# When GpSimd sends the dispatched rows of the first mixture of experts to their slots

## Chip, core and metric

The kernel runs on one core of a Trainium2 chip. The metric is the device time of one execution in microseconds (us), of which three runs are given. Its engines are TensorE (PE), VectorE (DVE), ScalarE (ACT), GpSimd (POOL) and SyncE (SP); each runs its own instruction list in order, and semaphores tie the lists together.

## What is computed

The input x has 4 sequences of 1024 tokens with 128 features. Four residual layers follow each other:

```python
x = x + scan(layernorm(x))        # a state-space scan over time
x = x + moe(layernorm(x))         # mixture of 8 experts, the first of two
x = x + longconv(layernorm(x))    # a gated convolution per sequence
x = x + moe(layernorm(x))         # the same mixture again
```

and the mixture is, with N = 4096 tokens, E = 8 experts and a capacity C = N / E = 512:

```python
probs = softmax(x @ Wr + br);  gate = max(probs);  idx = argmax(probs)
mask = one_hot(idx);  pos = (cumsum(mask, axis=0) * mask)
mask = mask * (pos < C)           # tokens past an expert's capacity are dropped
combine = gate * mask * one_hot(pos, C)
expert_in = einsum('nd,nec->ecd', x, combine)
h = relu(expert_in @ W1 + b1);  eo = h @ W2 + b2
out = einsum('ecd,nec->nd', eo, combine)
```

The position of a token in its expert is a running count over all tokens before it, so sequence 3 can be placed only after sequences 0, 1 and 2 are counted.

## The kernel before

**Data.** x stays in SBUF as 32 tiles of 128 tokens, 8 tiles for each sequence. A row is 132 numbers wide: 128 features and four columns with the token's number, factor, shift and gate. A "sequence" b below is what the change's words call a row of the batch; the four are 0 to 3.

**First mixture.** Sequence 0 isn't dispatched. All its tokens go through all 8 experts in a dense form (class Dense, 16 steps of TensorE: two halves of 512 tokens, 8 experts each, lines 1539, 1542 and 1550), with masks that leave each token its own expert. Sequences 1 to 3 are dispatched: for each, VectorE takes the statistics (lines 938, 941), `choose` finds the expert (lines 1017 to 1036), TensorE counts (lines 1052 to 1056, in bank 0), and `place` (line 1060) works out for each token the row of an HBM table `slots`, ending with the put at line 1086, which raises the semaphore `placed`. GpSimd's `scatter(n)` (line 1088) waits for `placed` to reach n + 1 and then issues 8 indirect DMAs (line 1092), one for each tile of 128 tokens; each writes 128 rows of 528 bytes to `slots`.

**From slots to experts.** SyncE (`Experts.sync`, line 1182) waits until all scatters of sequences 1, 2 and 3 have landed and then loads the 512 slots of one expert at a time (line 1190), four of them ahead of use; behind the fourth stand the convolution filter's taps, and later the replies. VectorE (`Experts.vector`, line 1354) scales the rows of the first experts (line 1365), prepares the kept part (line 1377) and, between the first kept part and the first reply, finishes the second half of the dense part (line 1475). TensorE turns and multiplies (lines 1228 to 1271), ScalarE takes the results from PSUM, VectorE makes the replies (line 1391).

**Orders.** All lists are written out by hand in `mixtures_and_conv`. TensorE: the counts of sequences 0 to 3 between dense steps, with the count of sequence 3 ahead of steps 4 to 15; then `turn_back` of the second half (lines 1568, 1572), the experts, and then the convolution. VectorE: statistics, choose and place of sequences 0 to 3; the filter; the dense finish of the first half (line 1475); first statistics of the convolution for sequence 0; the experts. ScalarE has the relus of the dense steps (line 1508) with the routing's parts between them. GpSimd, after the scan, has the list that the change touches: the scatters, the two memsets of `conv.clear` (lines 1645, 1646; the filter's first matmul on TensorE needs them), then the gathers of sequences 1 to 3 (line 1215), which wait for all replies of all experts to be stored, and the work of the convolution. The wait on `x_added` stands for the scan's last result.

**Second mixture.** The same parts over again after the convolution, with sequences 0 to 3 scattered and only half of sequence 3 dense. There the scatters are not changed.

Of the kernel before, what the change touches and what calls it, by code (L numbers as in the profile page):

```python
# [25 lines left out]
BATCH, SEQ, D = 4, 1024, 128  # L26
# [53 lines left out]
CREDIT = 2 * GROUPS  # L80
# [52 lines left out]
def need(eng, sem, count):  # L133

    eng.wait_ge(sem, count + CREDIT)
# [1283 lines left out]
class Dense:  # L1419
# [124 lines left out]
    def second(self, pe, s):  # L1544
        h, e = divmod(s, EXPERTS)
        pe.wait_ge(self.passed, self.s0 + s + 1 + CREDIT)
        if e == 0 and self.SUM[h] in self.TURN:

            pe.wait_ge(self.turned, self.k + h + 1 + CREDIT)
        pe.matmul(bank(self.ps, self.SUM[h]), self.m["w2"][:, e, :], self.hidden[:, s % 2, :], start=e == 0, stop=e == EXPERTS - 1).then_inc(self.added, 1)  # L1550
# [320 lines left out]
def mixtures_and_conv(plan, ps, m, t):  # L1871
# [5 lines left out]
    router = Router(plan, ps, m, tr)  # L1877
# [7 lines left out]
    @plan.on("sync")  # L1885
    def _(sp):
        load_weights(sp, m, t)
        conv.load(sp)
        for b in range(BATCH):
            need(sp, m["x_added"], 2 * b + 2)  # L1890
            store_rows(sp, m, 0, b)
        experts.sync(sp, 0, conv.filter_sync)
        experts.keep_last(sp)
        for b in range(BATCH):
            need(sp, conv.x_done, b + 1)
            store_rows(sp, m, 1, b)
        experts.sync(sp, 1)
        need(sp, late.done, 3)
        store_last(sp, m)
        sp.wait_ge(m["stored"][1], 16 * BATCH)  # L1900
        sp.wait_ge(m["last_stored"], 16)
        sp.wait_ge(experts.sent, experts.all_sent)
# [255 lines left out]
    @plan.on("gpsimd")  # L2158
    def _(pool):
        pool.wait_ge(m["prepared"], PREPARED)  # L2160
        router.scatter(pool, 1)
        need(pool, m["x_added"], 2 * BATCH)
        conv.clear(pool)
        router.scatter(pool, 2)
        router.scatter(pool, 3)

        for b in (1, 2):
            experts.gather(pool, b, 0)
            experts.gather(pool, b, 1)
        conv.bias(pool, 0)  # L2170
        experts.gather(pool, 3, 0)
        experts.gather(pool, 3, 1)
        conv.bias(pool, 1)
        conv.product(pool, 1)
        conv.bias(pool, 2)
        conv.bias(pool, 3)
        conv.product(pool, 2)
        router.scatter(pool, second(0))
        conv.product(pool, 3)
        for b in range(1, BATCH):  # L2180
            router.scatter(pool, second(b))
        experts.send(pool)
# [25 lines left out]
```

## Time and profile before

| | us |
|---|---|
| median of 3 runs | 458.99 |
| lowest, highest | 456.33, 459.06 |
| span of the profiled execution | 493.5 |
| TensorE busy in it | 372.6 |
| VectorE busy | 341.5 |
| ScalarE busy | 240.5 |
| GpSimd busy | 285.0 |

The span of the profiled execution is longer than the time of the runs. All times of the views below are us from that span's start. In the timelines, a line has the start, the length, the engine, the line of the kernel, the operation, what it writes and reads with shapes, how many instructions are merged in it, and in brackets how long the engine stood idle before it and who released it. The busy time of an indirect DMA on GpSimd is the time in which its descriptors are made, not that of the transfer. "remote" and "another core or an unknown queue" mark a wait whose releaser the profile doesn't know. PEclk is the granted clock of TensorE as a share of 2.4 GHz.

### The profile page before, as it was taken

The page shows a single profiled execution, that of the slowest core. Times are in us where ns is not written, and L with a number is a line of the kernel's source. Part 1 is how long each engine was busy: PE and PEld are TensorE (multiplying, and loading weights), DVE is VectorE, ACT ScalarE, POOL GpSimd, SP SyncE. Part 2 cuts the span into 40 slices and gives each one's busy share as a digit, 9 for nine tenths or more (in the row PEclk, how much of TensorE's full clock was granted, in tenths as well). Part 3 has the DMA queues.
Part 4 walks back from the last instruction along what each step waited for, and adds up shares of the span by engine and source line. Part 5 has one row for each costly group of instructions (what it writes and reads, how often), then busy time and mean ns, then how long its engine had stood idle before and what let it go on. Part 6 is the DMA issues. An engine that isn't in the chain of part 4 may idle for free.

```text
span 493.5 us, 5720 instructions
## 1 busy us (share of the span) xinstructions
PE 372.6 (75%) x1686; PEld 187.6 (38%) x1686; DVE 341.5 (69%) x770; ACT 240.5 (49%) x396; POOL 285.0 (58%) x196
## 2 busy tenths in 40 slices
PE   4889753676886977888439988885899878598692
PEld 3334310312412412424214355444566766244341
DVE  4898899999999999986220366763569855145341
ACT  2787835256556556626032338633687211336440
POOL 2142369699999999943724000178536665316764
PEclk9999955698788788799959999996789896579996
DMA  7114240872100100100302114211201121122201
GB/s 209 21 73 130 55 127 0 292 266 76 44 0 2 42 1 1 42 0 18 99 22 87 51 40 135 86 53 43 76 1 44 44 82 60 40 93 94 61 14 31
DMA packets 28555, 32.78 MB, mean 66 GB/s; under 512 B 5213, under 2 KB 20593, under 8 KB 28524
## 3 DMA queue, kind: packets, MB, share of 16 engines
q1 hardware_dynamic: 24268, 25.40, 16.6%
q0 software_dynamic: 3456, 6.31, 4.2%
q10 hardware_dynamic: 800, 0.71, 0.5%
q8 instruction: 14, 0.23, 0.2%
q14 instruction: 17, 0.14, 0.1%
HBM read 13.91 MB, written 19.38 MB: 67 GB/s over the span
## 4 chain that ended last, share of the span: by engine, by line
PE 37%; DVE 24%; issue 17%; ACT 9%; another core or an unknown queue 7%; POOL 3%; DVEq 2%; ACTq 1%; DMA 0%
DVE states L706 15%; PE ps L1539 5%; PE ps L1550 4%; PE ps L1758 3%; POOL states L851 2%; PE ps L1271 2%; PE ps L1003 2%; ACT scaled L1319 2%; PE ps L1859 2%; PE ps L1118 2%; PE ps L1542 2%; PE ps L1262 1%; PE ps L151 1%; PE ps L1844 1%
## 5 line engine op out<-in xcount | busy, mean ns | idle before, releaser
L851 POOL TENSOR_TENSOR states<-states,c_rows 128x1024 f32<-128x1024 f32 x60 | 143.5, 2427 | 18.9 <-DVE states L706 18.6
L706 DVE TENSOR_TENSOR_SCAN states<-ps,inp 128x1024 f32<-128x1024 f32 x64 | 140.5, 2259 | 0.2 <-issue 0.2
L700 ACT ACTIVATE ps<-ps,bias_p,scale_p 128x1024 f32<-128x1024 f32 x64 | 75.0, 1177 | 66.0 <-PE ps L694 65.9
L1092 POOL DMA_INDIRECT slots<-x,put x52 | 50.7, 975 | 49.1 <-DVE put L1086 35.2
L694 PE MATMUL ps<-stack,sel 96*128 96x512 bf16 x128 | 47.7, 466 | 40.2 <-DVE states L706 40.0
L1215 POOL DMA_INDIRECT x<-answers,put x24 | 23.6, 984 | 58.9 <-DMA answers<-reply 52.0
L1414 POOL DMA_INDIRECT out<-reply,home x32 | 31.8, 993 | 27.1 <-DVE reply L1391 19.1
L1391 DVE SCALAR_TENSOR_TENSOR reply<-ps,rows,kept 128x128 f32<-128x128 f32 x64 | 18.6, 344 | 30.7 <-PE ps L1271 19.4
L694 PEld LDWEIGHTS ps<-stack,sel 96*128 96x128 bf16 x128 | 9.1, 104 | 77.7 <-DVE states L706 71.3
L1508 ACT ACTIVATE d_hidden<-ps,b 128x512 f32<-128x512 f32 x24 | 16.4, 685 | 42.7 <-PE ps L1542 35.7
L728 PE MATMUL ps<-states,red 128*32 128x512 f32 x256 | 36.7, 679 | 0.2 <-POOL states L851 0.2
L1539 PE MATMUL ps<-d_rows_t,w 128*128 128x512 f32 x48 | 29.6, 704 | 2.9 <-ACT d_hot_t L1501 1.4
L1550 PE MATMUL ps<-d_hidden,w 128*128 128x512 f32 x48 | 28.4, 678 | 1.7 <-ACT d_hidden L1508 1.7
L1785 DVE SCALAR_TENSOR_TENSOR c_s<-c_u,c_w_tap,c_s 128x1024 f32<-128x1024 f32 (+1 forms) x20 | 20.5, 1066 | 4.3 <-ACT c_s L1775 3.9
L1271 PE MATMUL ps<-w,hidden 128*128 128x128 f32 x112 | 17.1, 299 | 8.2 <-ACT hidden L1333 7.8
L938 DVE BATCH_NORM_STATS2 stats<-x 128x6 f32<-128x128 f32 x96 | 19.8, 279 | 3.7 <-DMA x<-answers,put 2.4
L1271 PEld LDWEIGHTS ps<-w,hidden 128*128 128x128 f32 x112 | 14.4, 201 | 13.3 <-ACT hidden L1333 12.8
L151 PE MATMUL ps<-ones 128*128 128x512 bf16 x63 | 17.7, 426 | 1.5 <-issue 0.9
L1377 DVE SCALAR_TENSOR_TENSOR kept<-b,rows 128x128 f32<-128x128 f32 x64 | 18.1, 345 | 0.6
L1859 PE MATMUL ps<-c_w_out,c_z 128*128 128x128 f32 x64 | 12.8, 381 | 7.6 <-DVE c_z L1854 5.7
L293 POOL TENSOR_TENSOR in_rstd<-in_spread,neg_half 128x4 f32<-128x4 f32 x8 | 8.2, 1029 | 17.6 <-DVE in_spread L439 17.6
L289 POOL TENSOR_TENSOR rest<-states,part 128x1024 f32<-128x1024 f32 x4 | 8.7, 2167 | 16.5 <-ACT part L361 16.4
(199 smaller groups left out, 700.2 us busy)
## 6 DMA issues: line engine op xcount, KB each, us to landing
slots<-zero SPq DMA_DIRECT2D x8, 528.0 KB
rows<-slots SPq DMA_DIRECT2D x16, 264.0 KB
steps<-part SPq DMA_DIRECT2D x4, 768.0 KB, 3.3
stack<-steps SPq DMA_DIRECT2D x12, 256.0 KB, 4.2
answers<-x SPq DMA_DIRECT2D x4, 512.0 KB, 3.2
answers<-reply SPq DMA_DIRECT2D x8, 256.0 KB, 2.5
x<-in_x SPq DMA_DIRECT2D x3, 512.0 KB, 6.6
out<-x SPq DMA_DIRECT2D x3, 512.0 KB
```

Source lines behind the costliest of these rows:

```text
L694: last = pe.matmul(bank(ps, slot(b, u) + q), sel[0:PARTS * QUARTER, (g % QG) * P:(g % QG + 1) * P], stack[:, g // QG, bass.ds(b * SEQ + q ...
L700: act.activation(bank(ps, slot(b, u), 2), bank(ps, slot(b, u), 2), ACT.Exp, scale=m["scale_p"][:, group(u):group(u) + 1], bias=m["bias_p"] ...
L706: dve.tensor_tensor_scan(h[:, u * SEQ:(u + 1) * SEQ], bank(ps, slot(b, u), 2), inp[:, b * SEQ:(b + 1) * SEQ], 0.0, ALU.mult, ALU.add).then ...
L728: last = pe.matmul(ps[c * QUARTER:(c + 1) * QUARTER, (6 + q) * HALF:(7 + q) * HALF], red[:, r * QUARTER:(r + 1) * QUARTER], h[:, (QUARTERS ...
L851: eng.tensor_tensor(h[:, u * SEQ:(u + 1) * SEQ], h[:, u * SEQ:(u + 1) * SEQ], c_rows[:, b * SEQ:(b + 1) * SEQ], ALU.mult).then_inc(done, 1)
L1092: pool.indirect_dma_start(out=m["slots"][n // BATCH], out_offset=bass.IndirectOffsetOnAxis(m["put"][:, b, i:i + 1], 0), in_=m["x"][:, b * ...
L1215: pool.indirect_dma_start(out=m["x"][:, b * BT + i, 0:D], out_offset=None, in_=m["answers"], in_offset=bass.IndirectOffsetOnAxis(m["put"][ ...
L1271: last = pe.matmul(ps[:, at + j * D:at + (j + 1) * D], m["hidden"][:, e % 2, j * P:(j + 1) * P], m["w2"][:, e, :], start=True, stop=True)
L1414: pool.indirect_dma_start(out=m["out"], out_offset=bass.IndirectOffsetOnAxis(m["home"][:, e, j:j + 1], 0), in_=m["reply"][:, e, j * D:(j + ...
L1539: pe.matmul(at, self.m["w1"][:, e, :], self.rows_t[:, half], start=True, stop=False)
L1550: pe.matmul(bank(self.ps, self.SUM[h]), self.m["w2"][:, e, :], self.hidden[:, s % 2, :], start=e == 0, stop=e == EXPERTS - 1).then_inc(sel ...
L1859: last = pe.matmul(self.ps[:, self.OUT * HALF + i * D:self.OUT * HALF + (i + 1) * D], self.z[:, b % 2, i * P:(i + 1) * P], self.w_out[:, : ...
```

## The change

GpSimd's list waits for the end of the scan and clears before any scatter. Then it waits until `placed` is 4 (sequence 3 placed; `CREDIT` is a constant that is added to all these counts), and then sends the scatters of sequences 1, 2 and 3 one after the other. Before, sequence 1 was scattered as soon as it was placed, and 2 and 3 each when they were placed. What is scattered, and where, is the same.

```diff
@@ -2158,9 +2158,10 @@
     @plan.on("gpsimd")
     def _(pool):
         pool.wait_ge(m["prepared"], PREPARED)
-        router.scatter(pool, 1)
         need(pool, m["x_added"], 2 * BATCH)
         conv.clear(pool)
+        pool.wait_ge(router.placed, BATCH + CREDIT)
+        router.scatter(pool, 1)
         router.scatter(pool, 2)
         router.scatter(pool, 3)
 
```

## Rows read from the trace of the kernel before

**Rows 1.** Timeline of GpSimd, 200 to 300 us: start, length, engine, line, operation, idle before.

```profile
228.91 1.19 POOL L1092 DMA_INDIRECT slots<-x,put  x1 [13.25 <-DVE put L1086]
...
239.25 0.96 POOL L1092 DMA_INDIRECT slots<-x,put  x1 [0.17 <-issue]
...
248.09 0.96 POOL L1092 DMA_INDIRECT slots<-x,put  x1 [0.30 <-issue]
257.30 0.96 POOL L1092 DMA_INDIRECT slots<-x,put  x1 [8.25 <-DVE put L1086]
...
266.13 0.96 POOL L1092 DMA_INDIRECT slots<-x,put  x1 [0.30 <-issue]
```

**Rows 2.** Timeline of SyncE, 215 to 350 us.

```profile
268.53 1.76 SPq L1190 DMA_DIRECT2D rows<-slots  x4
```

**Rows 3.** Timeline of VectorE, 215 to 350 us.

```profile
231.11 0.23 DVE L1017 TENSOR_TENSOR logit<-row_logit,rstd 128x64 f32<-128x64 f32 x1 [0.65 <-ACT rstd L949]
...
236.82 0.23 DVE L1071 TENSOR_TENSOR cum<-ps,onehot 128x64 f32<-128x64 f32 x1 [3.05 <-remote]
...
240.27 0.64 DVE L941 BATCH_NORM_AGGREGATE moments<-stats 128x2 f32<-128x6 f32 x8
252.83 0.22 DVE L1017 TENSOR_TENSOR logit<-row_logit,rstd 128x64 f32<-128x64 f32 x1 [11.91 <-ACT rstd L949]
...
256.86 0.17 DVE L1086 TENSOR_TENSOR put<-offset,const 128x8 int32<-128x8 f32 x1
...
282.20 1.11 DVE L1726 TENSOR_SCALAR c_xn<-x,moments,rstd 128x128 f32<-128x128 f32 x4 [0.64 <-ACT rstd L949]
283.23 2.13 DVE L1365 TENSOR_SCALAR scaled<-rows 128x128 f32<-128x128 f32 x8
285.28 1.13 DVE L1377 SCALAR_TENSOR_TENSOR kept<-b,rows 128x128 f32<-128x128 f32 x4
289.14 1.12 DVE L1475 SCALAR_TENSOR_TENSOR x<-ps,x 128x128 f32<-128x128 f32 x4 [2.73 <-PE ps L1572]
```

**Rows 4.** Timeline of TensorE, 240 to 350 us.

```profile
255.21 2.05 PE L1539 MATMUL ps<-d_rows_t,w 128*128 128x512 f32 x2
...
259.50 1.02 PE L1539 MATMUL ps<-d_rows_t,w 128*128 128x512 f32 x2
...
264.36 1.02 PE L1539 MATMUL ps<-d_rows_t,w 128*128 128x512 f32 x2
...
266.59 1.02 PE L1539 MATMUL ps<-d_rows_t,w 128*128 128x512 f32 x2
...
288.87 0.38 PE L1228 MATMUL ps<-const,scaled 128*128 128x128 f32 x2
```

**Rows 5.** Chain of waits over the whole span: start, length, what.

```profile
by line: issue 17.0%; DVE states L706 14.5%; another core or an unknown queue 7.0%; PE ps L1539 4.6%; PE ps L1550 4.2%; PE ps L1758 3.3%; POOL states L851 2.4%; PE ps L1271 2.3%; PE ps L1003 2.1%; ACT scaled L1319 2.0%; PE ps L1859 1.9%; PE
...
239.66 7.77 another core or an unknown queue
247.47 4.16 another core or an unknown queue
```

**Rows 6.** Groups by line, 240 to 252 us: busy, mean ns, idle before.

```profile
L1052 PE MATMUL ps<-onehot,ones 128*128 128x64 bf16 x24 | 1.9, 195 | 7.9 <-issue 7.9
```

**Rows 7.** Same view of DMA queues, 240 to 252 us: packets, MB, share.

```profile
q0 software_dynamic: 256, 0.54, 13.6%
```

**Rows 8.** Timeline of all engines, 418 to 446 us, second mixture.

```profile
427.89 0.95 POOL L1092 DMA_INDIRECT slots<-x,put  x1 [0.30 <-issue]
...
430.36 12.71 SPq L1190 DMA_DIRECT2D rows<-slots  x5
...
433.20 2.14 DVE L1365 TENSOR_SCALAR scaled<-rows 128x128 f32<-128x128 f32 x8 [8.99 <-DMA rows<-slots]
```

**Rows 9.** Windows: busy and count per engine, PEclk, DMA share, GB/s.

```profile
338.00:340.00 2.00, 0.20 (x1) 0.00 (x0) 0.00 (x0) 0.00 (x0) 1.68 (x3) 0.50 0.18 49
...
346.00:348.00 2.00, 2.00 (x7) 1.38 (x6) 1.05 (x1) 0.00 (x0) 1.69 (x2) 0.50 0.24 64
```

## Prediction

> **What bounds the kernel now.** I read the timelines of the stretch that the change touches, engine by engine, then the chain of waits, then the second mixture, which has the same hand-over at another time.
>
> GpSimd first. The scatters of sequences 1 and 2 stand back to back from 228.91 to 249.05 us, and those of sequence 3 start at 257.30, when VectorE has placed it (the put at line 1086 ends at 257.03), and end at 267.09 [rows 1, 3]. One scatter every (266.13 - 257.30) / 7 = 1.261 us. SyncE loads the first slots at 268.53, which is 1.44 us after the last scatter's end [rows 2]. VectorE scales the first expert's rows only at 283.23, and by then they have long arrived; TensorE takes them at 288.87, because it is busy with sequence 0's dense experts until then [rows 3, 4]. So TensorE's dense steps set the time here, and the scatters have slack.
>
> How much? After its two scale groups and one kept group (283.23 to 285.28 + 1.13 = 286.41, so 3.18 us) VectorE has the second dense finish, which waits for TensorE and starts at 289.14 [rows 3]. The first scale may therefore start at 289.14 - 3.18 = 285.96 without delaying anything. That is the deadline.
>
> Second reading: what part of this is the recording. The profiled execution spans 493.5 us and the runs have a median of 458.99, a difference of 34.5. In the chain of waits "another core or an unknown queue" has 7.0% of the span, 34.5 us [rows 5]; one core runs, so no other core can be meant. Its largest pair is 7.77 and 4.16 us at 239.66 to 251.6. There ScalarE and VectorE stand still though what they wait for is long done, and 24 tiny matmuls of 0.2 us that wait for nothing stand with 7.9 us of idle time between them [rows 6]. My reading: these stalls belong to the recorded execution, and the undisturbed one is without them. The equality of two sums is an inference; the rival below prices the opposite.
>
> **The undisturbed clock.** Without them sequence 3 is placed earlier. VectorE's idle 3.05 us before the cum at 236.82 goes (a "remote" wait too), and the 11.91 us before the logit at 252.83 shrink to the 0.65 that sequence 2 had at the same instruction [rows 3]: 3.05 + 11.26 = 14.31 us, so the placing ends at 257.03 - 14.31 = 242.72. The dense steps follow 14.31 earlier, and one more gain comes: the step begun at 255.21 took 4.29 us to the next (255.21 to 259.50), a later one 2.23 (264.36 to 266.59) [rows 4]; the slow one stands after the stall. 2.06 more, so TensorE is 16.37 us earlier from there on, and the deadline is 285.96 - 16.37 = 269.59.
>
> **The change, part by part.**
>
> *Scatters of sequence 1 and 2 delayed.* Nothing is removed: 24 scatters before, 24 after. After the change they run as one block that starts 0.27 us after the placing (as at 257.30) and lasts 23 x 1.261 + 0.96 = 29.97 us. Before, the two first sets lay under the scan's tail and the placing; of this cover only sequence 3's 8 remain where they were.
>
> *Undisturbed.* The block runs from 242.99 to 272.96. Before, sequence 3's scatters would queue behind the earlier ones, from 249.35 to 259.14 (7 x 1.261 + 0.96 long), so the scatters now end 13.8 us later. SyncE's wait then takes 1.44 us [rows 1, 2], and from the load's issue to VectorE's first scale the second mixture shows 433.20 - 430.36 = 2.84 us, where VectorE really waited for the load [rows 8]. The first scale starts at 272.96 + 1.44 + 2.84 = 277.24. The deadline was 269.59: **7.65 us late**. By the recorded clock, with its stalls left in place, the same sum is 257.30 + 29.97 + 4.28 = 291.55 against 285.96, 5.6 late; I take 7.65.
>
> *What is behind the late wait.* On VectorE: two scales, kept, then the second dense finish, whose count the second tile of TensorE's expert stage needs. On SyncE: the four loads and behind them the filter taps, needed only after all experts. TensorE and ScalarE stand. Every engine runs the experts before the convolution in a fixed order, and the gathers of sequences 1 to 3 wait for all replies, so the lateness reaches the end whole.
>
> *The clock.* TensorE would be quiet from 288.87 - 16.37 = 272.5 to about 277.5, 5 us. At 338 to 340 us, in such a quiet, the granted clock was 0.50 (the 1.2 GHz level of 2.4), and still at 346 to 348 with the engine busy [rows 9]. A pair of 512-column matmuls took 2.05 us in the stretch after the stall against 1.02 [rows 4]. The first two experts have four such pairs or equals: 0 to 4.1 us. Most hide behind VectorE, which is itself late there with scale, kept and finish in a row; I take 0.5.
>
> *The wait on x_added and conv.clear.* They move ahead of scatter 1; two memsets of about 0.1 us. What needs them, the filter's first matmul, stands behind the placing of sequence 3 in TensorE's order, so this costs nothing. The added wait on placed is what scatter(3) waits for anyway.
>
> *A lower and an upper bound of the scatter's price.* 0.96 us is the instruction, 0.30 the gap before it [rows 1]. Without the gaps the block is 24 x 0.30 = 7.2 us shorter: 0.45 late. The first one of the first block took 1.19 instead of 0.96.
>
> Beside the new block run four tensor_scalar instructions of VectorE (1.11 us at 282.20, some 266 undisturbed) [rows 3], none of which ran beside a scatter before. The Trainium skill, page "SBUF — State Buffer", section "Who interferes with whom", says that a VectorE tensor_scalar can enter a mode in which it holds the port that GpSimd needs for writing descriptors, and one fully blocks. This speaks against the change: by it the block ends up to 1.1 us later and the time would be 468.2. No row here shows the two together.
>
> *Sum.* 458.99 + 7.65 + 0.5 = 467.1; I forecast **467.0 us**, slower by 1.7%.
>
> **Rivals.**
>
> *Hidden: within 1%.* If the scatter follows the last one with less of the 0.30 us gap, lateness falls by 0.24 us for each 0.01 of it; at 0.45 late the time is 459.5. For it: the recorded execution may widen gaps. Against it: the gap is 0.30 in almost every scatter, in stretches with and without stalls. It decides when the lateness is under 4.1 us (1% is 4.6 us, about what a measurement of this kernel can tell from no change; 0.5 of it is the clock's).
>
> *The stalls are real: faster.* Then the scatters cause them: they begin while scatters are under way and end when the queue falls silent [rows 1, 5]. Between 240 and 252 us the only traffic is GpSimd's [rows 7]. With the scatters held back, the placing ends at 242.72 and the experts start at 277.24 instead of 285.96, 8.7 us earlier: 450.3. New stalls beside the new block hit the dense steps, but up to 7.65 us of them are hidden by the scatters; the gain is gone when they exceed 16.4. For it: stalls at 239 and 247, each with scatters. Against it: the two sums of 34.5.
> The Trainium skill, page "Runtime: NRT & Kernel Launch", section "Instruction fetch mechanics", has each engine fetch its instructions through a DMA queue of its own, mostly hidden. A starved fetch would be the mechanism, but this case's queue view has no instruction packet at all in 240 to 252 [rows 7].
>
> *Later still.* If TensorE stays at the low clock for both experts (4.1 us) the time is 458.99 + 7.65 + 4.1 = 470.7.
>
> **How the numbers follow.** Forecast (463.6 to 470) 0.60; hidden 0.20; stalls real 0.15; later still 0.05. The range leaves out the faster case and the tail: 456.5 to 471; the forecast's own is 463.6 to 470. Faster by over 1%: 0.15. Within 1%: 0.20. Slower by over 1%: 0.65.
>
> **What the new profile would show.** Right: GpSimd has 24 scatters in one block of 30 us at a 1.26 us spacing; the stall at 240 to 252 us is gone or moved; VectorE's first scale at line 1365 waits for the DMA of rows, with TensorE idle some microseconds after the second turn_back, and the first scale 4.3 us after the last scatter's end. Wrong: VectorE not waiting there; TensorE's dense steps stretched so that the load is again early; a profile span that shrinks by 10 us while the runs grow would show that the stalls were the recording's, and runs that shrink with it that they were real.

## The result

| | before | changed |
|---|---|---|
| median, us | 457.66 (4 runs) | 465.57 (4 runs) |
| lowest, highest | 455.2, 459.06 | 463.2, 467.38 |
| span of the profiled execution | 493.5 | 464.5 |
| TensorE, VectorE, ScalarE, GpSimd busy | 372.6, 341.5, 240.5, 285.0 | 365.7, 343.8, 240.8, 286.4 |

The changed kernel is slower: the ratio of its runs to those of before is 1.0194, with a 95% interval of 1.0162 to 1.0226, which is 8.9 us (7.4 to 10.3) on 457.66; the two medians of the table are 7.9 apart. The forecast was 467.0.

The two spans can't be compared with each other: the profiled execution of before was a disturbed one. For every later run the span is known too, and there the time is the span plus 1.7 to 1.9 us; by that rule the execution of 493.5 us was a single one of about 495. So the kernel before was profiled once more, as the first experiment below, and the rows of the changed kernel are read beside that one (span 454.9) wherever a duration matters.

**The changed kernel, engine by engine.** The page's first line and its part 4, the chain that ended last:

```profile
span 464.5 us, 5721 instructions
...
DVE 30%; PE 24%; issue 22%; POOL 11%; ACT 8%; DVEq 3%; DMA 1%; ACTq 1%; POOLq 0%
DVE states L706 17%; POOL x L1215 5%; POOL slots L1092 4%; PE ps L1539 3%; PE ps L1271 2%; ACT scaled L1319 2%; PE ps L1550 2%; PE ps L1262 2%; DVE c_s L1785 2%; PE ps L1255 1%; DVE stats L938 1%; ACT hidden L1333 1%; PE ps L560 1%; POOL ou
```

The scatters (line 1092) of the first mixture are in the chain now; in the kernel before they were not. "Another core or an unknown queue" is gone too, but that isn't the change's doing (e1 below). The timeline of GpSimd, which answers to [rows 1]:

```profile
234.90 0.11 POOL L1646 MEMSET c_u<- 128x8 f32 x1
244.01 1.19 POOL L1092 DMA_INDIRECT slots<-x,put  x1 [9.01 <-DVE put L1086]
245.50 0.96 POOL L1092 DMA_INDIRECT slots<-x,put  x1 [0.30 <-issue]
...
265.70 0.95 POOL L1092 DMA_INDIRECT slots<-x,put  x1 [0.30 <-issue]
266.96 0.96 POOL L1092 DMA_INDIRECT slots<-x,put  x1 [0.30 <-issue]
268.23 0.96 POOL L1092 DMA_INDIRECT slots<-x,put  x1 [0.31 <-issue]
...
273.28 0.96 POOL L1092 DMA_INDIRECT slots<-x,put  x1 [0.30 <-issue]
```

One block of 24 scatters from 244.01 to 274.24 us, 30.23 us long, the spacing (273.28 - 245.50) / 22 = 1.263. SyncE then, as in [rows 2]:

```profile
275.68 1.76 SPq L1190 DMA_DIRECT2D rows<-slots  x4
```

and VectorE, as in [rows 3]:

```profile
243.54 0.17 DVE L1086 TENSOR_TENSOR put<-offset,const 128x8 int32<-128x8 f32 x1
...
266.90 1.11 DVE L1726 TENSOR_SCALAR c_xn<-x,moments,rstd 128x128 f32<-128x128 f32 x4 [0.64 <-ACT rstd L949]
278.45 2.14 DVE L1365 TENSOR_SCALAR scaled<-rows 128x128 f32<-128x128 f32 x8 [10.43 <-issue]
280.50 1.13 DVE L1377 SCALAR_TENSOR_TENSOR kept<-b,rows 128x128 f32<-128x128 f32 x4
281.78 1.12 DVE L1475 SCALAR_TENSOR_TENSOR x<-ps,x 128x128 f32<-128x128 f32 x4
...
283.85 0.35 DVE L1391 SCALAR_TENSOR_TENSOR reply<-ps,rows,kept 128x128 f32<-128x128 f32 x1 [0.51 <-PE ps L1243]
```

VectorE stands 10.43 us before its first scale. The view names no releaser there ("issue"), but the scale is the instruction that waits for the first load, and it comes 2.77 us after SyncE issued that load. Behind it stand the kept group and the second dense finish, which now starts at 281.78 without idle time before it: it no longer waits for TensorE. The last row is the second reply. TensorE, as in [rows 4]:

```profile
272.57 1.16 PE L1572 MATMUL ps<-const,d_sum 128*128 128x128 f32 x8
279.05 0.66 PE L1228 MATMUL ps<-const,scaled 128*128 128x128 f32 x2 [5.32 <-DVE scaled L1365]
...
286.19 1.70 PE L1262 MATMUL ps<-rows_t,w 128*128 128x512 f32 x2 [0.25 <-ACT rows_t L1327]
...
308.35 0.60 PE L1118 MATMUL ps<-const,c_xn 128*128 128x128 f32 x4
```

Its dense part ends at 273.73, and it stands 5.32 us until VectorE has scaled the first tile. The last row is the convolution's first transposition, the end of the experts. And the windows, as in [rows 9]:

```profile
274.00:278.00 4.00, 0.00 (x0) 0.00 (x0) 0.00 (x0) 0.00 (x0) 0.24 (x1) 0.89 0.37 107
278.00:282.00 4.00, 2.77 (x11) 2.30 (x12) 3.41 (x13) 1.32 (x5) 0.00 (x0) 0.50 0.56 183
282.00:286.00 4.00, 3.48 (x15) 2.92 (x14) 1.97 (x8) 1.44 (x4) 0.00 (x0) 0.50 0.23 35
286.00:290.00 4.00, 3.03 (x14) 1.84 (x14) 2.73 (x10) 0.83 (x2) 0.00 (x0) 0.83 0.49 135
```

After the wait the granted clock is 0.50, the 1.2 GHz level, for the first expert, and back at 2.4 GHz within 286 to 290.

### The profile page after: what moved, and what is told of

Read it like the earlier page. It is cut to its first block, busy times and chain, and to the rows that moved or that the text cites. A ratio compares the mean times of both kernels' runs of the same rounds, so it can differ in the third digit from the quotient of the medians.

```text
span 464.5 us, 5721 instructions
## 1 busy us (share of the span) xinstructions
PE 365.7 (79%) x1686; PEld 181.4 (39%) x1686; DVE 343.8 (74%) x770; ACT 240.8 (52%) x396; POOL 286.4 (62%) x196
## 4 chain that ended last, share of the span: by engine, by line
DVE 30%; PE 24%; issue 22%; POOL 11%; ACT 8%; DVEq 3%; DMA 1%; ACTq 1%; POOLq 0%
DVE states L706 17%; POOL x L1215 5%; POOL slots L1092 4%; PE ps L1539 3%; PE ps L1271 2%; ACT scaled L1319 2%; PE ps L1550 2%; PE ps L1262 2%; DVE c_s L1785 2%; PE ps L1255 1%; DVE stats L938 1%; ACT hidden L1333 1%; PE ps L560 1%; POOL out L1414 1%; PE ps L728 1%
## 5 line engine op out<-in xcount | busy, mean ns | idle before, releaser
L1215 POOL DMA_INDIRECT x<-answers,put x24 | 24.6, 1025 | 45.1 <-DMA answers<-reply 38.2
L1785 DVE SCALAR_TENSOR_TENSOR c_s<-c_u,c_w_tap,c_s 128x1024 f32<-128x1024 f32 (+1 forms) x20 | 22.7, 1174 | 1.8 <-ACT c_s L1775 1.3
L1365 DVE TENSOR_SCALAR scaled<-rows 128x128 f32<-128x128 f32 x24 | 6.7, 348 | 20.8 <-issue 10.4
L151 PE MATMUL ps<-ones 128*128 128x512 bf16 x63 | 16.5, 403 | 1.8 <-POOL states L851 1.4
L1758 PE MATMUL ps<-c_xt,c_w_in 128*128 128x512 f32 x32 | 15.8, 616 | 2.3 <-ACT c_xt L1126 1.5
```

The lines of the kernel that those rows point to most:

```text
L1215: pool.indirect_dma_start(out=m["x"][:, b * BT + i, 0:D], out_offset=None, in_=m["answers"], in_offset=bass.IndirectOffsetOnAxis(m["put"][ ...
L1785: last = dve.scalar_tensor_tensor(out=self.s[:, q, s, at:at + n], in0=self.u[:, q, s, at + j:at + j + n], scalar=self.w_tap[:, s, j:j + 1] ...
```

## The experiments

**The measure.** The runs of one kernel scatter by some 3 us, but one stretch of the profile repeats within 0.1 us: from the start of the put of sequence 3 (line 1086) to the start of the convolution's first transposition (line 1118). It is 56.07 in the kernel before, and 64.81 and 64.80 in two profiles of the changed one. What lies before it and behind it differs by up to 3.9 and 2.3 us from profile to profile in kernels that do the same there, so this stretch carries the small differences below; each is from one profile. All ratios are to the runs of the kernel before that were taken beside them.

| kernel | scatters in the late block | stretch, us | more than before | ratio (95% interval) |
|---|---|---|---|---|
| e1, kernel before | 0 | 56.07 | | 1.0008 (0.9995 to 1.0020) |
| e4, order only | 0 | 56.14 | 0.07 | 1.0015 (0.9995 to 1.0035) |
| e2, two sequences late | 16 | 56.11 | 0.04 | 1.0001 (0.9982 to 1.0020) |
| e3, twenty late | 20 | 57.92 | 1.85 | 1.0051 (1.0013 to 1.0089) |
| e5, the changed kernel | 24 | 64.80 | 8.73 | 1.0194 (1.0158 to 1.0230) |
| e10, two more | 26 | 67.90 | 11.83 | 1.0261 (1.0216 to 1.0306) |
| e6, four more | 28 | 69.91 | 13.84 | 1.0351 (1.0305 to 1.0396) |
| e7, clock kept | 24 | 63.31 | 7.24 | 1.0187 (1.0144 to 1.0229) |
| e8, finish first | 24 | 62.83 | 6.76 | 1.0133 (1.0098 to 1.0168) |
| e9, both | 24 | 61.80 | 5.73 | 1.0119 (1.0090 to 1.0148) |

The theory is that of the prediction: the scatters have a deadline, set by TensorE's dense steps and VectorE's queue, and only what lies past it costs. Its rivals: the stalls of the profile of before are real and caused by scatters; and every scatter held back costs its share.

### e1: the kernel before once more

No edit.

> The kernel before, unchanged, to have its profile a second time. If the stalls at 240 to 252 us belong to that one recorded execution, the span here is near the run's time (455 to 460 us), VectorE places sequence 3 by 243 us, the scatters form one block of 24 from 229 to 259 us, and 'another core or an unknown queue' is gone from the chain. If the scatters cause the stalls in every execution, the span is again near 493 us with 12 us of stall in the same place. Time: the same, ratio 1.00.

The span is 454.9 us, and no piece of the chain is put down to an unknown queue. VectorE:

```profile
230.96 0.23 DVE L1017 TENSOR_TENSOR logit<-row_logit,rstd 128x64 f32<-128x64 f32 x1 [0.65 <-ACT rstd L949]
...
234.07 0.23 DVE L1071 TENSOR_TENSOR cum<-ps,onehot 128x64 f32<-128x64 f32 x1 [0.46 <-PE ps L1056]
...
238.83 0.23 DVE L1017 TENSOR_TENSOR logit<-row_logit,rstd 128x64 f32<-128x64 f32 x1 [0.65 <-ACT rstd L949]
...
242.82 0.17 DVE L1086 TENSOR_TENSOR put<-offset,const 128x8 int32<-128x8 f32 x1
...
267.18 2.14 DVE L1365 TENSOR_SCALAR scaled<-rows 128x128 f32<-128x128 f32 x8
...
273.08 1.13 DVE L1475 SCALAR_TENSOR_TENSOR x<-ps,x 128x128 f32<-128x128 f32 x4 [2.71 <-PE ps L1572]
```

The cum at line 1071 waits 0.46 us where [rows 3] had 3.05, and the logit of sequence 3 waits 0.65 instead of 11.91. Sequence 3 is placed at 242.99. TensorE:

```profile
239.31 0.86 PE L1052 MATMUL ps<-onehot,ones 128*128 128x64 bf16 x24
...
241.13 1.10 PE L1539 MATMUL ps<-d_rows_t,w 128*128 128x512 f32 x2
...
243.45 1.02 PE L1539 MATMUL ps<-d_rows_t,w 128*128 128x512 f32 x2
...
272.81 0.38 PE L1228 MATMUL ps<-const,scaled 128*128 128x128 f32 x2
...
277.31 1.13 PE L1262 MATMUL ps<-rows_t,w 128*128 128x512 f32 x2 [0.45 <-ACT rows_t L1327]
...
298.89 0.60 PE L1118 MATMUL ps<-const,c_xn 128*128 128x128 f32 x4
```

The 24 small matmuls of the count run in 0.86 us without a gap ([rows 6] had 7.9 us of gaps), the dense step begun at 241.13 takes 2.32 us and not 4.29, and TensorE takes the first expert's rows at 272.81. GpSimd:

```profile
228.75 1.19 POOL L1092 DMA_INDIRECT slots<-x,put  x1 [13.28 <-DVE put L1086]
...
258.04 0.96 POOL L1092 DMA_INDIRECT slots<-x,put  x1 [0.30 <-issue]
```

The 24 scatters are one block here too, from 228.75 to 259.00, with 0.30 us between them. So the stalls at 240 to 252 us are not a property of the kernel, nor of scatters: those of sequences 1 and 2, issued at the same times, cause none. The rival in which they are real falls.

### e2, e3, e4: parts of the change

e2 leaves sequence 1 where it was and holds back 2 and 3:

```diff
         router.scatter(pool, 1)
         need(pool, m["x_added"], 2 * BATCH)
         conv.clear(pool)
+        pool.wait_ge(router.placed, BATCH + CREDIT)
         router.scatter(pool, 2)
```

> Sequence 1 is scattered as before; only 2 and 3 wait for the last placing. Slack theory: the late block has 16 scatters and ends 8 x 1.263 = 10.1 us earlier than in the changed kernel, whose first scale came 7.9 us after its deadline; so there are 2.2 us to spare and the time is that of before, within 0.3%. Rival, each scatter that is held back costs its share because a block beside the dense steps slows them: 16 of 24 give 5.3 us, ratio 1.012.

Nothing is lost: 56.11 and a ratio of 1.0001. Sixteen of 24 scatters held back cost nothing, so there is no price for each.

e3 sends half of sequence 1 early (`scatter` takes a first and a last tile):

```diff
-        router.scatter(pool, 1)
+        router.scatter(pool, 1, 0, HT)
         need(pool, m["x_added"], 2 * BATCH)
         conv.clear(pool)
+        pool.wait_ge(router.placed, BATCH + CREDIT)
+        router.scatter(pool, 1, HT)
         router.scatter(pool, 2)
```

> Four tiles of sequence 1 are scattered at once, the other 20 scatters wait. Slack theory: 4 x 1.263 = 5.05 us less than the changed kernel's 7.9, so 2.9 us late, and 0 to 1 us for the clock: +2.9 to +3.9 us, ratio 1.006 to 1.009; TensorE idle about 0.3 us before the experts. Rival (a price for each scatter held back): 20/24 of 8 us, +6.6 us, ratio 1.014.

1.85 us in the stretch, 2.3 (0.6 to 4.1) by the runs: the rival's 6.6 falls, and the theory's 2.9 to 3.9 is too much. VectorE and TensorE show why:

```profile
271.06 2.14 DVE L1365 TENSOR_SCALAR scaled<-rows 128x128 f32<-128x128 f32 x8 [5.25 <-issue]
...
274.40 1.12 DVE L1475 SCALAR_TENSOR_TENSOR x<-ps,x 128x128 f32<-128x128 f32 x4
275.61 0.35 DVE L1391 SCALAR_TENSOR_TENSOR reply<-ps,rows,kept 128x128 f32<-128x128 f32 x1
```

```profile
270.37 1.16 PE L1572 MATMUL ps<-const,d_sum 128*128 128x128 f32 x8
271.66 0.42 PE L1228 MATMUL ps<-const,scaled 128*128 128x128 f32 x2
```

From the put (241.34) to the second finish it is 33.06 us, in e1 30.26 (242.82 to 273.08): 2.80 us late, as expected. The expert stage ends only 1.85 late, because in the kernel before VectorE stands 0.75 us between the finish and the first reply, and here it hardly does: that makes up 0.66 us, and shorter waits before the replies behind it another 0.29. And TensorE barely waits (271.53 to 271.66); its granted clock stays 1.00 in every 2 us window from 268 to 292.

e4 makes the other half of the edit alone, the order of the list:

```diff
-        router.scatter(pool, 1)
         need(pool, m["x_added"], 2 * BATCH)
         conv.clear(pool)
+        router.scatter(pool, 1)
         router.scatter(pool, 2)
```

> Only the order moves: the wait for the end of the scan and the two memsets stand ahead of scatter 1; nothing waits for the last placing. Sequence 1's scatters then start some 5 us later (at 235 instead of 230 us) and the block of 24 ends at 265 instead of 259 us, still before the deadline for its end of about 265.5. Slack theory: 0 to +0.5 us, ratio 1.000 to 1.001. Rival, moving the first scatter is what costs: ratio above 1.01.

The block starts at 235.89 and ends at 266.15; the stretch is 0.07 us longer. This block ends at the deadline: the second finish comes 30.74 us after the put (243.75 to 274.49), 0.48 later than in e1, and the idle time before the first reply takes that up (32.18 against 32.13). The order costs nothing; what costs is the wait for the last placing.

### e5, e6, e10: the changed kernel, and more

e5 is the changed kernel, as the measure of what was run beside it:

> The changed kernel again, as the common measure of the three beside it: ratio 1.016 to 1.023 to the kernel before.

1.0194 again. e6 puts four more scatters at the head of the block, of tiles of sequence 0 whose slots and replies nothing else uses (SyncE waits for them too):

```diff
         pool.wait_ge(router.placed, BATCH + CREDIT)
+        router.scatter(pool, 0, HT)
         router.scatter(pool, 1)
```

> The changed kernel with four more scatters at the head of the block (half of sequence 0, into slots that nothing else uses and whose replies nobody reads). Slack theory: past the deadline each scatter costs its full 1.263 us, 5.05 us over the changed kernel; ratio 1.030 to the kernel before. Rival, part of the block is still hidden behind something: less than 3 us more, ratio under 1.026.

The stretch is 5.11 us longer than the changed kernel's, against 5.05 expected: past the deadline each scatter costs its whole 1.26 us. But the runs say more: 472.35 against 464.72 us in medians, 7.6, and a ratio of 1.0351 where 1.030 was expected. In the two profiles the part behind the stretch is 2.3 us longer (158.3 against 156.0). This lies at the end of the kernel, where GpSimd sends the replies of the second mixture (its last instruction is the kernel's last but the landing). GpSimd there, and the first reply of VectorE:

```profile
413.27 0.95 POOL L1092 DMA_INDIRECT slots<-x,put  x1 [0.30 <-issue]
428.24 0.99 POOL L1416 DMA_INDIRECT out<-reply,home  x1 [14.01 <-issue]
```

```profile
424.74 0.35 DVE L1393 SCALAR_TENSOR_TENSOR reply<-ps,rows,kept 128x128 f32<-128x128 f32 x1 [2.64 <-PE ps L1245]
```

The first send comes 3.50 us after the first reply, without a releaser. In e5 it is 1.26 us (418.14 to 419.40). The view of the DMA queues has a packet on the instruction queue q14 at 426 to 427 us, between that reply and that send. In e5, e1 and e10 the nearest one comes when the first send has begun: at 420 to 421 (send at 419.40), 413 to 414 (411.75) and 423 to 424 (422.97). The number of packets says nothing: 17 in e6, 18 in e5, and both in runs without the delay. The place of the packet points to a fetch of GpSimd's own instructions, which four added scatters have moved to where nothing hides it. e10 adds two instead of four, to tell this from an effect of being late:

> The changed kernel with two more scatters at the head of the block instead of four. Slack theory: 2 x 1.263 = 2.5 us more, from the placing to the convolution 67.3 us. In the run with four more, the stretch after GpSimd's last scatter of the second mixture was another 2.3 us longer: its first send of replies came 3.5 us after the reply instead of 1.3. If that belongs to the place in GpSimd's instruction list at which its instructions are fetched, it depends on the number of added instructions and can be absent or at another send here (ratio 1.025 if absent); if it belongs to the later time, it is here as well (ratio 1.030).

```profile
422.97 0.99 POOL L1416 DMA_INDIRECT out<-reply,home  x1 [10.45 <-DVE reply L1393]
```

```profile
421.71 0.35 DVE L1393 SCALAR_TENSOR_TENSOR reply<-ps,rows,kept 128x128 f32<-128x128 f32 x1 [1.45 <-PE ps L1245]
```

1.26 us again, and a ratio of 1.0261, near the 1.025 expected for this case: a block that ends later does not by itself delay the send. That the number of added instructions decides fits both runs, but only two and four were tried. That it is a fetch rests on the place of one packet, on a queue that the view does not name as GpSimd's, and is not shown. The stretch of e10 is 3.10 us longer than the changed kernel's, and 2.53 were expected; the clock came back later there (its matmul pair at 288.99 took 2.06 us, the one of the changed kernel 1.70), which is 0.4 of the 0.6 us.

### e7, e8, e9: what stands behind the wait

e7 fills TensorE's idle time with matmuls of ones, of which nobody reads the result:

```diff
         pe.wait_ge(dense.done, 1 + CREDIT)
+        keep_clock(pe, m, ps, 2, 22)
         experts.tensor(pe, 0, dense.done)
```

> The changed kernel with 22 matmuls of ones (some 4.7 us) on TensorE while it would wait for the rows; their result is overwritten. If the low granted clock after the wait is part of the price, the first expert's matmuls run at full clock and the time falls by 0.5 to 1.5 us against the changed kernel (ratio to before about 1.017). Rival, the first expert is bound by VectorE's queue (scale, kept, finish, reply) and the clock is hidden: no difference, under 0.3 us.

```profile
277.82 0.54 PE L1228 MATMUL ps<-const,scaled 128*128 128x128 f32 x2 [0.62 <-issue]
...
281.98 0.46 PE L1243 MATMUL ps<-w,hidden 128*128 128x128 f32 x2 [1.69 <-DVE x L1475]
...
284.00 1.12 PE L1262 MATMUL ps<-rows_t,w 128*128 128x512 f32 x2 [0.39 <-ACT rows_t L1327]
```

```profile
278.00:282.00 4.00, 2.03 (x13) 1.45 (x12) 3.77 (x15) 1.85 (x7) 0.00 (x0) 1.00 0.32 99
282.00:286.00 4.00, 2.83 (x15) 1.78 (x15) 3.09 (x11) 1.64 (x3) 0.00 (x0) 1.00 0.22 48
```

The clock is 1.00 throughout, the pair of matmuls for the second expert takes 1.12 us and not 1.70, and the stretch is 1.49 us shorter. The runs don't resolve it (1.0187 against 1.0194), the stretch does. And the next wait shows: at 281.98 TensorE stands 1.69 us for VectorE's dense finish, the last in VectorE's queue. e8 moves that finish ahead of the wait for the rows:

```diff
+        if between is not None:
+            between(dve)
         scale(0)
         for e in range(EXPERTS):
             if e == 0:
                 scale(1)
             keep(e)
-            if between is not None and e == 0:
-                between(dve)
```

> The changed kernel with VectorE's second dense finish ahead of its wait for the rows instead of behind the two scales and the first kept part. If that queue behind the wait is part of the price, the finish (1.1 us) runs in the idle time and the time falls by 0.5 to 1.2 us against the changed kernel. Rival, at the low clock TensorE is the later one and nothing falls: under 0.3 us.

```profile
271.76 1.13 DVE L1475 SCALAR_TENSOR_TENSOR x<-ps,x 128x128 f32<-128x128 f32 x4 [5.84 <-PE ps L1572]
276.42 2.14 DVE L1365 TENSOR_SCALAR scaled<-rows 128x128 f32<-128x128 f32 x8 [3.53 <-DMA rows<-slots]
...
279.94 0.35 DVE L1391 SCALAR_TENSOR_TENSOR reply<-ps,rows,kept 128x128 f32<-128x128 f32 x1 [0.34 <-PE ps L1243]
```

The finish runs at 271.76 in idle time, and the stretch is 1.97 us shorter, more than the 0.5 to 1.2 expected. The windows show a second gain:

```profile
278.00:282.00 4.00, 4.00 (x21) 3.85 (x22) 2.66 (x10) 1.89 (x6) 0.00 (x0) 0.60 0.14 34
282.00:286.00 4.00, 2.83 (x17) 1.76 (x15) 2.82 (x10) 1.27 (x2) 0.00 (x0) 1.00 0.47 135
```

With the finish out of the way TensorE's work comes closer together (4.00 us busy of 4 from 278 to 282), and its clock is back at 1.00 from 282 on, 5 us after its first expert matmul (277.01); in the changed kernel it is still 0.50 at 286, 7 us after it (279.05). By the runs 1.0133 against 1.0194. e9 has both edits:

> The changed kernel with both edits: the matmuls of ones in TensorE's idle time and the dense finish ahead of VectorE's wait. If the price is the wait for the rows plus two things behind it (low clock, VectorE's queue), both being gone leaves TensorE's wait alone: from the placing of sequence 3 to the convolution's first transposition 56.1 us (the kernel before) plus 5 to 6 us, 61.1 to 62.1, against 64.8 for the changed kernel; time about 3 us below it. If the two hide one another, as each alone gave 1.5 and 2.0 us, together no more than 2.5 us: 62.3 or more.

61.80, in the expected 61.1 to 62.1: 3.00 us less than the changed kernel, where the two alone gave 1.49 + 1.97 = 3.46, so they overlap by 0.5. With the clock kept in both (e7 against e9), moving the finish is worth 1.51 us. What is left over the kernel before is 5.73, and of that TensorE's later start is 5.34 (from the put to its first expert matmul 35.33 us against 29.99). No version here beats the kernel before: the best with all 24 scatters late, e9, is 1.2% slower.

## Why the prediction was right, and where it was not

**The undisturbed clock: right.** The prediction took 14.31 us of stall out of the profile of before and put the placing's end at 242.72; e1 has 242.99. It put the second dense finish at 289.14 - 16.37 = 272.77; e1 has 273.08. All later steps rest on this, and without it the same sum would have been 5.6 us of lateness and not 7.65.

**But for a reason that was half wrong.** It said that the stalls belong to the recording. What is shown is that they belong to that one execution: e1 and all other profiled executions have none, though they are recorded in the same way and their times are the span plus 1.8 us. The equality on which the argument stood, 34.5 us twice, was partly a coincidence: against e1 the disturbed span is 38.6 us longer, the waits named unknown plus their consequences, such as the slow step of 4.29 us. What disturbed it is open; it did not come again, and no run tests it.

**The block: right.** 24 scatters, 30.23 us long (29.97 forecast), spacing 1.263 (1.261). The first scatter, which took 1.19 us instead of 0.96, is 0.23 of the 0.26 us more. From the last scatter's end to the load 1.44 us, as forecast, and from the load to the first scale 2.77 instead of 2.84.

**The deadline and the lateness: right.** 7.65 us were forecast for the second dense finish. Measured from the put it came after 38.24 us in the changed kernel (38.39 in e5) and after 30.26 in e1: 7.98 late (8.13). e2 (nothing lost with 16) and e3 (a finish 2.80 us late with 20) place the bend between 16 and 20 late scatters, at 20 - 2.80 / 1.263 = 17.8 by e3; e6 (5.11 us for four more) shows the full price past it. The scatters do not slow the dense steps beside them: those end 30.19 us after the put in the changed kernel (273.73) and 30.16 in e1 (272.98).

**The clock: the size about right, the reason not.** 0.5 us was taken for the low clock, because most of its cost was thought to hide behind VectorE. The net is 8.73 - 7.98 = 0.75, and that the two are close is partly luck. The clock's cost is not hidden: in the changed kernel VectorE stands 0.51 us for TensorE before the second reply (283.85), and with the clock kept the stretch is 1.49 us shorter (e7). What offsets it is a term that the prediction left out: about 0.95 us of lateness is made up in small idle times of VectorE (e3: 2.80 late, 1.85 lost; e7: 8.18 late, 7.24 lost).

**The rule on the shared port: not seen.** The Trainium skill, "SBUF — State Buffer", "Who interferes with whom", would have let the four tensor_scalar instructions at line 1726 hold up the scatters. They ran from 266.90 to 268.01 (1.11 us, and 1.12 in e1 with no scatter beside them), and the scatters beside them start at 265.70, 266.96 and 268.23, 1.26 and 1.27 us apart, like all others. The 1.1 us that the prediction allowed for it is zero here.

**The rivals.** "Hidden": the gap of 0.30 us between scatters is in every run. "The stalls are real": fell with e1. "Later still": the clock was low for the first expert and a part of the second, not for both.

**The total.** 458.99 + 8.1 were forecast as 467.0; the change measured is 8.9 (7.4 to 10.3), and its base turned out as 457.66 with one more run (27 later runs have a median of 456.25). So the change was put 0.8 us too low and the base 1.3 or more too high, and the two errors cancel in part.

## What to carry to other kernels

A wait that was added cost nothing here until the block behind it passed a deadline; idle times behind it took up nearly 1 us more, and then every further microsecond counted in full. Find the deadline (who needs the result, less what that engine does between the arrival and the next thing somebody waits for), and count what is issued behind the wait, one by one. Here 16 held-back scatters were free, and eight more cost 8.7 us. Where a profile has waits whose releaser had long been done, on several engines at once, and its span is far above the runs (493.5 against 459 here), profile again, or take them out before summing.

When an engine must wait anyway, what it will do next without the awaited data should stand ahead of the wait: the dense finish moved ahead gave 1.97 of 8.73 us back, and keeping TensorE busy 1.49.

## What the runs showed that was not expected

Four scatters added near the middle of GpSimd's list made its first send some 180 us later come 2.2 us late (e6), and two did not (e10); a single packet on an instruction queue stands ahead of the late one, where other runs have it behind. As the kernel ends with 32 such sends in a row, some 1.3 us each, what delays the first delays the end. A change in the number of an engine's instructions can so move the time by 2 us somewhere else, and an experiment that adds instructions should be read in the stretch that it touches as well as in its total.
